# A state-space layer with a routed feed-forward: exponentials two pairs ahead, other banks and later steps, gelus split from the accumulator

### What does this kernel compute?

```python
h = _layernorm(x) * (1 + ca) + sa
x, z = split(h @ in_proj_w.T);  x = silu(conv4(x) + conv_b)
dt_r, Bm, Cm = split(einsum('hod,blhd->blho', x_proj_w, x))
delta = softplus(einsum('hdr,blhr->blhd', dt_proj_w, dt_r) + dt_proj_b)
def step(s, inp):                       # over the 512 tokens; A = -exp(A_log)
    s = s * exp(d_t[..., None] * A) + (d_t * u_t)[..., None] * B_t[:, :, None, :]
    return s, einsum('bhdn,bhn->bhd', s, C_t)
y = (ys + x * Dskip) * silu(z);  x = x0 + ga * (y @ out_proj_w.T)
h = _layernorm(x) * (1 + cb) + sb;  e = argmax(h @ Wr + br)      # per token
y = gelu(gelu(h @ W1[e] + b1[e]) @ W2[e] + b2[e]) @ W3[e] + b3[e]
x = x + gb * y
```

### Which lines change?

In the units, ScalarE issues the decays of a pair two steps ahead instead of one. The products of B's columns move from step 4 and bank 1 to step 1 and bank 0, and their copy to step 1, before the softplus. The output projection writes to bank 1 and its residual moves from the end of the steps 7 into the first step of the next unit, between its two scans; the transposes of the normalised tokens go to bank 0. The router's products move from the first step of head 0 to step 6 of head 2, and its logits to step 7 there. The rounding step of the softplus, `back`, the copy of y, GpSimd's split and the pieces of the second norm move one or two steps later. In the feed-forward, the gelus write in place in PSUM, VectorE splits them from there two at a time, `ps1` grows from two banks to four, `ps2` packs two results to a bank, and TensorE waits for the splits of a block before instead of for gelus of the same one. The diff, cut to its core (some step shifts of the second norm, the lines ahead of the first unit and changed callers are left out), with 16 columns of indentation taken off:

```diff
 NA = len(TURNED)
-SCALED_AT = ((3,), (4,), (), (5,), (6, 7), (), (), ())
+SCALED_AT = ((3,), (4,), (), (5, 6), (7,), (), (), ())
 NT = B * TT
...
         for t in range(TT):
-            mm = pe.matmul(psG[:, 1, t * NS:(t + 1) * NS], u[:, h % 2, t * P:(t + 1) * P],
+            mm = pe.matmul(psG[:, 0, t * NS:(t + 1) * NS], u[:, h % 2, t * P:(t + 1) * P],
                            xp_w[:, h, 0:NS], start=True, stop=True)
...
         mm.then_inc(s_sum, 1)
-    def guest(b, h, k, first, last):
+    def guest(b, h, k, first, second, last):
         if h == 0 and not first:
...
             wait(pe, s_y0, b)
-            out_mm(k, 0)
+            out_mm(k, 1)
         if h == 1 and not last:
...
                 wait(pe, s_hT, (b + 1) * DC + 1)
-            else:
-                wait(pe, s_zs, b * H + 4)
-            turn(xn, k, 1, s_t1)
+            turn(xn, k, 0, s_t1)
         if h == 1 and not first:
-            out_mm(2 + k, 0)
+            out_mm(2 + k, 1)
+        if h == 2 and k == 0 and not (first or second):
+            router_mm(b - 2)
         if h == 3 and not first:
...
             turn(h2n, k, k, s_t2)
-    def guest_left(b, h, k, first, last):
-        if h == 0 and k == 0 and not first:
+    def guest_left(b, h, bank, first, second, last):
+        if h == 0 and bank == 1 and not first:
             wait(pe, s_x2, (b - 1) * 2 + 1)
-        if h == 1 and k == 0 and not first:
+        if h == 1 and bank == 0 and not last:
+            wait(pe, s_hT, (b + 2) * DC)
+        if h == 1 and bank == 1 and not first:
             wait(pe, s_x2, b * 2)
-        if h == 1 and k == 1 and not last:
-            wait(pe, s_hT, (b + 2) * DC)
+        if h == 2 and bank == 1 and not (first or second):
+            wait(pe, s_lg, b - 1)
         if h == 3 and not first:
-            wait(pe, s_h2T, (b - 1) * DC + k + 1)
-    def guest_before(b, h, k, first, second, last):
+            wait(pe, s_h2T, (b - 1) * DC + bank + 1)
+    def guest_before(b, h, bank, first, second, last):
         if h > 0:
-            guest_left(b, h - 1, k, first, last)
+            guest_left(b, h - 1, bank, first, second, last)
         elif not (first or second):
-            guest_left(b - 1, H - 1, k, False, False)
+            guest_left(b - 1, H - 1, bank, False, False, False)
     def unit(b, h, first, second, last):
...
                 sums(q, h, g - 3)
-            elif g == 0 and not (first and h == 0):
-                sums(q - 1, h, NP - 3)
-                sums(q - 1, h, NP - 2)
-            elif g == 1 and not (first and h == 0):
-                sums(q - 1, h, NP - 1)
-            if g == 0:
-                if prep_b:
-                    wait(pe, s_u, vb + 1)
-                    guest_before(b, h, 0, first, second, last)
-                    xdbl_mm(vb, hb)
+            elif not (first and h == 0):
+                sums(q - 1, h, NP - 3 + g)
+            if g == 0 and prep_b:
+                wait(pe, s_u, vb + 1)
+                guest_before(b, h, 0, first, second, last)
+                xdbl_mm(vb, hb)
             if g == 1 and prep_b:
+                wait(pe, s_xds, vb + 1)
+                bt_mm(vb, hb)
                 wait(pe, s_zs, vb + 1)
                 guest_before(b, h, 1, first, second, last)
-                if h == 0 and not (first or second):
-                    wait(pe, s_lg, b - 1)
                 dt_mm(vb, hb)
             if g == 2 and prep_a:
-                wait(pe, s_xds, vb + 1)
+                wait(pe, s_bts, vb + 1)
                 if h == 2:
...
                 xin_mm(va, ha)
-            if g == 3 and not (first and h == 0):
+            if g in (3, 4) and prep_a:
+                conv_mm(va, ha, g - 3)
+            if g == 4 and not (first and h == 0):
                 if prep_b:
...
                 back(q - 1)
-            if g in (3, 4) and prep_a:
-                conv_mm(va, ha, g - 3)
-            if g == 4 and prep_b:
-                if first and h == 0:
-                    wait(pe, s_ln, (vb + 1) * 2)
-                else:
-                    wait(pe, s_yT, q)
-                bt_mm(vb, hb)
             if g == 5 and prep_a:
...
                 wait(pe, s_yT, q)
-                wait(pe, s_bts, vb + 1)
                 zin_mm(va, ha)
...
             if g in (6, 7):
-                if g == 6 and prep_a:
+                if prep_a:
                     wait(pe, s_u, va + 1)
-                elif g == 6:
-                    wait(pe, s_xds, vb + 1 if prep_b else vb)
-                elif prep_a:
                     wait(pe, s_zs, va + 1)
                 else:
+                    wait(pe, s_bts, vb + 1 if prep_b else vb)
                     wait(pe, s_yT, q)
-                guest(b, h, g - 6, first, last)
-            if g == 0 and h == 0 and not (first or second):
-                wait(pe, s_zs, vb + 1)
-                guest_before(b, h, 1, first, second, last)
-                router_mm(b - 2)
+                guest(b, h, g - 6, first, second, last)
     wait(pe, s_xn1, TT)
...
             xdbl_mm(0, 0)
+            wait(pe, s_xds, 1)
+            bt_mm(0, 0)
             wait(pe, s_zs, 1)
-            bt_mm(0, 0)
-            wait(pe, s_bts, 1)
             dt_mm(0, 0)
...
         wait(act, s_sc, (v - 1) * NA)
-        act.activation(bt[:, h % 2].rearrange("p t n -> p (t n)"), psG[:, 1, 0:TT * NS],
+        act.activation(bt[:, h % 2].rearrange("p t n -> p (t n)"), psG[:, 0, 0:TT * NS],
                        ACT.Copy).then_inc(s_bts, 1)
+    def last_in_slot(i):
+        return RT if i >= RT else i + NA - max(j for j in range(NA) if j % RT == i % RT)
     def scaled(q, h, g):
...
         wait(act, s_bts, q + 1)
-        wait(act, s_T, k if g == TURNED[0] else k - RT + 1)
+        wait(act, s_T, k - last_in_slot(TURNED.index(g)) + 1)
         for t in range(TT):
...
                 act.preload_act_table_set(EXP_LN)
-            if g < NP - 1:
-                decays(q, h, g + 1)
+            if g < NP - 2:
+                decays(q, h, g + 2)
             elif prep_b:
-                decays(vb, hb, 0)
+                decays(vb, hb, g + 2 - NP)
             for k in SCALED_AT[g]:
...
             if g == 1 and prep_b:
+                bt_copy(vb, hb)
                 softplus(vb, hb)
...
                 x_copy(va)
-            if g == 3 and not (first and h == 0):
+            if g == 4 and not (first and h == 0):
                 y_copy(q - 1, (h + H - 1) % H)
-            if g == 4 and prep_b:
-                bt_copy(vb, hb)
             if h == 2 and g == 0:
                 put_y0(b)
-            if h == 2 and g == 4 and not first:
+            if h == 2 and g == 5 and not first:
                 guess_rstd(b - 1, rs2, s_ve2, s_rg2)
...
                 if h == 1 and not last:
-                    modulated(b + 1, g - 6, 1)
+                    modulated(b + 1, g - 6, 0)
                 if h == 3 and not first:
...
                 product(b, h, g)
-                if g == 0 and prep:
-                    wait(pool, s_prod, q * NP + 1)
+                if g == 2 and prep:
+                    wait(pool, s_prod, q * NP + 3)
                     split(v, vh)
...
                           ALU.mult).then_inc(s_gate, 1)
-    def scans(q, h, g):
+    def scans(q, h, g, between=None):
         p = q * NP + g
...
                                data1=psB[:, g % 2, 1, :], initial=0.0, op0=ALU.mult, op1=ALU.add)
+        if between is not None:
+            residual(*between)
         wait(dve, s_mulB, p + 1)
...
                     wait(dve, s_st1, (b + 2) * TT)
-                scans(q, h, g)
+                scans(q, h, g, (b - 1, h - 1, 1) if h in (1, 2) and g == 0 and not first else None)
                 prep = not (last and h == H - 1)
...
                     gate(q - 1, (h + H - 1) % H)
-                if g == 2 and prep:
+                if g == 3 and prep:
                     rounded(q + 1)
...
                     continue
-                if h in (0, 1) and g == 7:
-                    residual(b - 1, h, 0)
-                if h == 2 and g == 0:
+                if h == 2 and g == 1:
                     norm2_stats(b - 1)
-                if h == 2 and g == 1:
+                if h == 2 and g == 2:
                     aggregate(st2, mv2, s_mv2)
-                if h == 3 and g == 2:
+                if h == 3 and g == 3:
                     scale2(b - 1)
-                if h == 3 and g == 3:
+                if h == 3 and g == 4:
                     shift2(b - 1)
-                if h == 0 and g == 0 and not second:
+                if h == 2 and g == 7 and not second:
                     logits_out(b - 2)
...
 psT = ps("psT", [P, DC, BLK])
-ps1 = ps("ps1", [P, 2, 2, BLK])
-ps2 = ps("ps2", [P, M2, L])
+ps1 = ps("ps1", [P, M1 // 2, 2, BLK])
+ps2 = ps("ps2", [P, M2 // 2, 2, BLK])
 ps3 = psR[:].rearrange("p k t e -> p (k t e)").rearrange("p (r d) -> p r d", r=RT)
...
             if m % 2 == 0:
```

(63 more changed lines are left out.)

### Where does the old version spend its time?

One profiled execution on the slowest core, in us unless ns is written; L12 is line 12 of the kernel. 1 busy time (PEld: TensorE's weight loads), 2 busy tenths in 40 slices (PEclk: granted clock), 3 DMA queues, 4 the chain that ended last, 5 costly groups with the idle time before them and its releaser, 6 DMA issues. The chain is left out here.

```text
span 1645.1 us, 29537 instructions
## 1 busy us (share of the span) xinstructions
PE 1374.7 (84%) x8894; PEld 1133.4 (69%) x8894; DVE 1252.1 (76%) x1813; ACT 951.2 (58%) x1963; POOL 1065.3 (65%) x776
## 2 busy tenths in 40 slices
PE   4688898888888897898798888865389998899996
PEld 2366676666666675576566666654289998899996
DVE  2398988898888888898889788992776557755566
ACT  2587877777777787687777777740241224322231
POOL 3388787887877888878778787781363334533343
PEclk8799999899899999899989989985599999999998
DMA  3233433524353354353352534431551116211141
GB/s 96 117 142 146 164 154 129 195 115 180 117 193 128 122 186 154 130 186 122 128 206 103 179 123 175 148 122 46 177 162 44 51 58 191 56 51 51 52 134 28
DMA packets 56188, 208.32 MB, mean 127 GB/s; under 512 B 8983, under 2 KB 33047, under 8 KB 47792
## 3 DMA queue, kind: packets, MB, share of 16 engines
q1 hardware_dynamic: 48880, 187.01, 31.2%
q0 software_dynamic: 7232, 20.46, 4.6%
HBM read 189.58 MB, written 18.91 MB: 127 GB/s over the span
## 5 line engine op out<-in xcount | busy, mean ns | idle before, releaser
L863 POOL TENSOR_TENSOR sc<-st,cbc 128x1024 f32<-128x1024 f32 x256 | 610.6, 2393 | 190.3 <-DVE st L1025 164.0
L1022 DVE TENSOR_TENSOR_SCAN st<-dA,psB 128x512 f32<-128x512 f32 x256 | 311.0, 1215 | 65.4 <-ACT dA L738 52.0
L738 ACT ACTIVATE dA<-delta,a_neg 128x512 f32<-128x512 f32 x512 | 337.4, 717 | 12.1 <-issue 8.2
L1025 DVE TENSOR_TENSOR_SCAN st<-dA,psB 128x512 f32<-128x512 f32 x256 | 305.7, 1194 | 0.0
L491 PE MATMUL psY<-ident,sc 128*128 128x128 f32 x2048 | 270.3, 279 | 28.1 <-POOL sc L863 28.1
L491 PEld LDWEIGHTS psY<-ident,sc 128*128 128x128 f32 x2048 | 241.0, 144 | 43.6 <-POOL sc L863 31.8
L463 PE MATMUL psB<-bch,sel 128*128 128x512 f32 x352 | 168.6, 524 | 114.2 <-DVE st L1025 113.9
L463 PEld LDWEIGHTS psB<-bch,sel 128*128 128x128 f32 x352 | 65.5, 201 | 208.5 <-DVE st L1025 171.2
L1385 PE MATMUL ps<-g1h,w2h 128*128 128x256 f32 x640 | 181.8, 284 | 0.0
L1387 PE MATMUL ps<-g1h,w2l 128*128 128x256 f32 x640 | 180.1, 281 | 0.0
L1386 PE MATMUL ps<-g1l,w2h 128*128 128x256 f32 x640 | 180.0, 281 | 0.0
(11 more groups left out here) (196 smaller groups left out, 2971.4 us busy)
## 6 DMA issues: line engine op xcount, KB each, us to landing
cbc<-c_rows SPq DMA_DIRECT2D x64, 2048.0 KB, 7.3
stage<-in_w SPq DMA_DIRECT2D x30, 512.0 KB, 7.4
stage<-in_w SPq DMA_DIRECT2D x6, 1024.0 KB, 5.7
xa<-in_x_in SPq DMA_DIRECT2D x8, 512.0 KB, 7.2
xr<-in_x_in SPq DMA_DIRECT2D x8, 512.0 KB, 5.8
mbc<-mod_rows SPq DMA_DIRECT2D x8, 512.0 KB, 6.5
x_gb_rows<-x2b SPq DMA_DIRECT2D x8, 512.0 KB, 9.3
x_gb_rows<-mbc SPq DMA_DIRECT2D x8, 512.0 KB, 10.1
```

The lines of the kernel that those rows point to most:

```text
L738: act.activation(dA[:, g % RA, i, :], delta[:, h % 2, :], ACT.Exp, scale=a_neg[:, h, n:n + 1]).then_inc(s_dA, 1)
L863: pool.tensor_tensor(sc[:, g % RP], st[:, g % RS], cbc[:, g // (NP // 2), 2 * g % NP:2 * g % NP + 2, :], ALU.mult).then_inc(s_prod, 1)
L1022: dve.tensor_tensor_scan(out=st[:, g % RS, 1, :], data0=dA[:, g % RA, 1, :], data1=psB[:, g % 2, 1, :], initial=0.0, op0=ALU.mult, op1=ALU ...
L1025: dve.tensor_tensor_scan(out=st[:, g % RS, 0, :], data0=dA[:, g % RA, 0, :], data1=psB[:, g % 2, 0, :], initial=0.0, op0=ALU.mult, op1=ALU ...
```

### How fast was the old version?

| what | value |
|---|---|
| time, median of 3 runs | 1643.08 us (1642.75 to 1647.83) |
| the profiled execution | 1646.84 us |
| span of the profile | 1645.1 us |
| PE busy | 1374.7 us (84%) |
| DVE busy | 1252.1 us (76%) |
| POOL busy | 1065.3 us (65%) |
| ACT busy | 951.2 us (58%) |

### Faster or slower?

Run time went down by 6.4%.

The kernel after takes 1539.72 us (median of 4 runs, 1536.59 to 1547.18), the kernel before beside it 1645.45 us (4 runs, 1642.75 to 1647.86). The ratio is 0.9364 with a 95% interval of 0.9325 to 0.9404: faster by 6.4%.

The account below looks back on a forecast made before the run. No engine full in the units, VectorE and TensorE following each other through two psB buffers; TensorE sets the feed-forward's pace. 1,643 − 60 (units) − 12 (feed-forward) gives 1,571 us, range 1,520 to 1,630 us.

Parts of the forecast that it names:

- Removing VectorE's waits pays in the units: Units: curing four VectorE waits, scaled to about 117 us over some 1,000 us; half taken, about 60 us.
- The four waits add up term by term: Units, 300 to 1,000 us: decays 32.5 us, output projection 23.0, softplus 16.7, router's logits 9.5; 81.7 us together.
- The residual comes only some 2.6 us later against waits of up to 3.3: Units, first step: residual between two scans comes only 2.6 us later, against waits up to 3.3 us; reason for caution.
- The feed-forward gives 12 us: Feed-forward: four ps1 banks mostly remove TensorE's 17.9 us of gelu waits, some returns; VectorE's splits off the path; 12 us.
- TensorE ends the gain where it is nearly as busy as VectorE: Units: TensorE, busy 204.88 of 240 us, can't give back more than about 34 us in 240.
- The way to slower, `du` late at the start of a unit: Unit starts: B's products delay the softplus, VectorE stalls 1 to 2 us in 32 units; about 1,680 us, chance 0.10.

### Why was the prediction right, and where its terms were off?

The time, 1539.72 us, lies within the forecast of 1,520 to 1,630 us and 31 us under its point of 1,571 us. The mechanism was right in the units. In the feed-forward the term was three times too small, and the cause that the forecast named for it was not the main one.

**What made the kernel faster.** The first part, the units, fell from 1038.6 to 969.2 us, because VectorE, with the same 910 us of work, is idle 55.6 us in place of 129.3. The largest piece of those that were taken back singly is the place of the residual, the addition of the output projection to the layer's input: with only that put back to the end of a unit the kernel took 1584.25 us, 44.5 us more, and VectorE's wait for the output projection was 48.1 us instead of 5.4. With only the exponentials of the decays issued one step ahead again it took 1560.23 us, 20.5 us more. The second part, the feed-forward, fell from 455.7 to 419.2 us, mainly because VectorE's splits no longer read the gelus from SBUF while GpSimd works there: that alone, put into the kernel before for layer 2's gelus, brought it from 1647.32 to 1620.79 us and the feed-forward down by 26.3 of the 36.5 us.

**Removing VectorE's waits pays in the units: right, and nearly right in size.** The forecast took half of the 117 us that it scaled from four waits of VectorE (for the decays, the output projection, the softplus and the router's logits), 60 us. The four came to 111.8 us over all the units, fell by 104.3, and 29.7 us of waits for `du`, the product that each unit's multiplies read, and for the sums in `psY` came new; the units lost 69.4 us.

**The four waits add up term by term: wrong, hidden in the half.** The half was taken because TensorE is nearly as busy as VectorE, and what took back part of the gain was waits at other readers, so that it came out near is partly luck. The largest term was the wait for the decays. With the decays issued two steps ahead in the kernel before and nothing else changed, the units lost 9.7 us: the wait fell from 52.0 to 1.1 us, and 39.7 us of it stood again at the next readers. With the moves in place the same cure was worth 23.6 us of units.

**The residual comes only some 2.6 us later against waits of up to 3.3: too cautious.** The forecast doubted that a residual 2.6 us later could cure a wait of 3.3. Those 2.6 us are a multiply and a scan of the next unit, done while the products run, and the wait for the output projection fell from 28.2 us to 5.4. What the forecast left out is what stands behind it: with the residual at the end of the unit TensorE waits 2.8 to 3.3 us for VectorE's first scans of the next unit, in one such place it then ran 8.3 us at a granted clock of 0.50, and VectorE waited 30.4 us for the sums in all instead of 13.2. So the residual was the largest piece that was tried, and the forecast held it for a doubtful one.

**The feed-forward gives 12 us: the term that was mis-sized, 36.5 us measured.** Three steps failed in it. TensorE's wait for gelus was read from a stretch that ended before the last change of expert, 17.9 us of 24.7. What follows a wait was left out: TensorE stood still for 5.2 us in one of them and then ran at a granted clock of 0.50, 1.2 GHz, for 3.8 us; over the feed-forward the same recorded matmuls were busy 427.13 us before, at a mean granted clock of 0.96, and 415.38 after, at 0.99; these 11.75 us with the 24.7 us make 36.4. And the cause was put down to two banks of `ps1`, and VectorE's splits were called off that path. In the kernel before, four banks alone gave 12.2 us of feed-forward, and reading layer 2's gelus from PSUM alone 26.3. The splits were on the path: beside GpSimd's subtractions they took 2.4 to 2.5 us instead of 0.3 to 0.4, and in the trace of before the subtractions of the second layer's gelus have a mean of 604 ns, those of the first 425 ns, for one form.

**TensorE ends the gain where it is nearly as busy as VectorE: not reached.** In the units it is busy 862 of 969 us now, VectorE 914.

**The way to slower, `du` late at the start of a unit: seen, and small.** VectorE waits for it 18.4 us after, in 7 places of the 32 units, up to 2.7 us each. In six of them the unit begins with one of the moved residuals: with these put back to the end of the unit the wait for `du` was 2.6 us in all, so most of it has taken the place of the wait in front of the residual. With the rounding of the softplus put back one step it was 18.5 us, no shorter.

**What stays open.** Of the moves other than the residual, the earlier B columns and softplus, the banks and the router were not taken apart. The softplus wait went (22.1 us to none) by an earlier writer, since with the rounding put back in its old step VectorE waited 2.5 us; which of the moves brought the writer forward was not tried. The last 10.2 us of the feed-forward's gain, over what layer 2's source alone gave, were not divided between layer 1's source, the pairs of splits and the banks.

### What carries over to other kernels?

A wait of an engine that runs in program order is not a price by itself: its cure is worth what is left when the next reader is no longer early, so look at what stands right behind it. Where an engine would wait for a result at the end of a stage, let it first do work of the next stage that does not need the result. When a group's mean differs from that of the same form elsewhere, look at its longest instructions and at what GpSimd does then. Where TensorE waits, count the slower clock after the wait as well as the wait.

### What did the runs show of the hardware?

A VectorE instruction of 0.29 or 0.43 us that reads `gr` in SBUF took as long as a GpSimd `TENSOR_TENSOR` (2.4 us) when the two met, and again for the next one, so that three or four short splits lasted as long as GpSimd's four subtractions (9.72 us in the place shown). This held for a cast with one input and for a subtraction with two. The Trainium skill, "SBUF — State Buffer", "Who interferes with whom", states that a VectorE instruction with two inputs in SBUF contends with a GpSimd instruction that reads SBUF, that a VectorE instruction in a two-port mode, which a cast can enter, contends with GpSimd too, and that the one which issues first has the shared pair of ports for its whole length while the other is blocked. The trace agrees, with 2.42 to 2.47 us against 0.29 and 0.43.

From PSUM the same splits were not held: 416 and 424 ns mean over 80 each, beside the same subtractions. The cast is slower there than an unheld one from SBUF, 416 against 290 ns. The Trainium skill, "VectorE: DVE Perf Modes", "Why PSUM operands drop a tier", states that the two-port mode needs both SBUF read ports, so that an operand in PSUM rules it out. The trace agrees in direction, 416 against 290 ns, and here the slower cast was the better one.
